# Gating the expert rows inside the loop and adding them to the output by the scatter

### What is the reference?

```python
x = x + ga * attention(layernorm(x) * (1 + ca) + sa)      # x: 8 x 256 x 128
h = layernorm(x) * (1 + cb) + sb                          # 2048 tokens of 128
probs, idx = top_k(softmax(h @ Wr + br), 2)               # 2 of 8 experts
probs = probs / probs.sum(axis=-1, keepdims=True)
y = relu(layernorm(relu(h @ W1[e] + b1[e])) @ W2[e] + b2[e])
y = layernorm(y, g2[e], be2[e])                           # be2: shift of the expert
x = x + gb * sum over the token's two experts of gate[e] * y
```

### Which lines change?

- The gather brings, beside the row and gb, the two gates of the token. VectorE picks the gate of each slot (four tiles at a time, `slot_gates`) and multiplies it into the reciprocal deviation (`gated`), which the last operation of a tile applies.
- The scatter adds to the output in DRAM instead of writing to a buffer. Ahead of it the residual with the shift is stored to the output. The shift is computed ahead of the loop, by one matmul a group.
- Two rows of one token come from different experts and could meet, so SyncE permits scatters (`may_send`): at the first tile of another expert only when the scatter before has landed, else when the one before that with its semaphore has. GpSimd also waits for the scatter two before.
- The loads, the combination and the stores behind the loop are gone.
- Ahead of the loop GpSimd takes over three of the W2 scalings from ScalarE, the table of experts from VectorE, and an addition of the shift sb, which an accumulating DMA did before. W1 has six buffers instead of four.
- The output has 256 spare rows, into which padding slots scatter, and which are cut off on return.

```diff
@@ sync @@
+            def may_send(t):
+                need = sp.value_load(gotab[0:1, t:t + 1], min_val=16, max_val=16 * (2 + NS // U))
+                sp.wait_ge(s_res[(t - 1) % U], need)
+                sp.sem_inc(go, 1)
...
+                if t == WS - 1:
+                    sp.wait_ge(etab_ok, 2)
+                    residual_out(0)
+                    residual_out(1)
+                if t == WS:
+                    residual_out(2)
+                    residual_out(3)
+                for n in range(1, NS):
+                    if GO[n] == t:
+                        may_send(n)
 
             for u in range(U):
-                sp.wait_ge(s_res[u], 16 * len(range(u, NS, U)))
-            for g in range(G):
-                for k in (1, 0):
-                    sp.dma_start(Y[:, k, g * TG:(g + 1) * TG, :],
-                                 results[k * T + g * TG * P:k * T + (g + 1) * TG * P, :]
-                                 .rearrange("(t p) d -> p t d", p=P)).then_inc(s_y[k][g], 16)
-            for b in range(B):
-                sp.wait_ge(f_out, b + 1)
-                sp.dma_start(out_v[:, b * C:(b + 1) * C, :], xn[:, b * C:(b + 1) * C, :]).then_inc(s_out, 16)
-            sp.wait_ge(s_out, 16 * B)
+                sp.wait_ge(s_res[u], 16 + 16 * len(range(u, NS, U)))
@@ gpsimd @@
             def send(t):
-                gp.indirect_dma_start(results, bass.IndirectOffsetOnAxis(into[:, t:t + 1], 0),
-                                      yo[:, t % U, :], None).then_inc(s_res[t % U], 16)
+                gp.indirect_dma_start(out, bass.IndirectOffsetOnAxis(into[:, t:t + 1], 0),
+                                      yo[:, t % U, :], None, compute_op=ALU.add).then_inc(s_res[t % U], 16)
...
             for t in range(NS):
                 if t + AHEAD < NS:
                     if t + AHEAD >= UX:
                         gp.wait_ge(l_yb, t + AHEAD - UX + 1)
                     gather(t + AHEAD)
                 gp.wait_ge(l_yb, t + 1)
+                if t >= 1:
+                    gp.wait_ge(go, t)
+                if t >= 2:
+                    gp.wait_ge(s_res[(t - 2) % U], 32 + (t - 2) // U * 16)
                 send(t)
@@ vector @@
+            def slot_gates(t):
+                n = min(UG, NS - t)
+                for i in range(t, t + n):
+                    ve.wait_ge(s_xg[i % UX], i // UX * 16 + 16)
+                me.then(v.tensor_tensor(gs2[:, 0:n, :], XG[:, t % UX:t % UX + n, D:D + TOP], rankmask[:, t:t + n, :], ALU.mult))
+                v.tensor_tensor(num[:, t:t + n], gs2[:, 0:n, 0], gs2[:, 0:n, 1], ALU.add).then_inc(num_ok, 1)
...
+            def gated(t):
+                ve.wait_ge(num_ok, t // UG + 1)
+                ve.wait_ge(l_rstd, t + 2)
+                v.tensor_tensor(rg[:, t % U:t % U + 1], rss[:, (t + 1) % U, 0:1], num[:, t:t + 1], ALU.mult).then_inc(l_gate, 1)
+
             def finished(t):
                 ve.wait_ge(l_yg, t + 1)
-                ve.wait_ge(l_rstd, t + 2)
+                ve.wait_ge(l_gate, t + 1)
                 if t >= U:
-                    ve.wait_ge(s_res[t % U], t // U * 16)
-                v.scalar_tensor_tensor(yo[:, t % U, :], yr[:, t % U, :], rss[:, (t + 1) % U, 0:1],
-                                       XG[:, t % UX, D:2 * D], ALU.mult, ALU.mult).then_inc(l_yb, 1)
+                    ve.wait_ge(s_res[t % U], 16 + t // U * 16)
+                v.scalar_tensor_tensor(yo[:, t % U, :], yr[:, t % U, :], rg[:, t % U:t % U + 1],
+                                       XG[:, t % UX, D + TOP:HW], ALU.mult, ALU.mult).then_inc(l_yb, 1)
```

More of the change, by code:

```diff
@@ L40 @@
 AHEAD = 14
-WS = 4
+WS = 6
+HW = 2 * D + TOP
 YB = (4, 5, 2)
 EL = 1
+WP = 3
+SHB = (6, 0, 4, 5)
+UG = 4
+GO = tuple(min(NS - 1, (77 + 114 * t // 10) // 10) for t in range(NS))
 D1 = D + 1
@@ L63 @@
 K_CTR = K_B + B
-K_N = K_CTR + P
+K_MSK = K_CTR + P
+K_GO = K_MSK + NT
+K_N = K_GO + NS
 A_C, A_MOD, A_N = 0, B, B + 6 * D
@@ L106, in constants @@
     c[:, K_T:K_T + NS] = np.arange(NS)
-    c[:, K_SP:K_SP + NS] = TOP * T - (T - 1) + P * np.arange(NS)[None, :] + np.arange(P)[:, None]
+    c[:, K_SP:K_SP + NS] = T - (T - 1) + P * (np.arange(NS)[None, :] % 2) + np.arange(P)[:, None]
+    c[:, K_MSK:K_MSK + NT] = np.arange(P)[:, None] // E == np.arange(NT)[None, :]
+    c[:, K_GO:K_GO + NS] = 16 + 16 * (np.maximum(np.arange(NS) - 1, 0) // U)
     c[:, K_CTR:K_CTR + P] = np.eye(P) - 1.0 / D
@@ L113, in constants, with build @@
     return c.astype(np.float32)
-def build(nc, x, packa, packb, packl, rowpack, b2, bo, br, W1, W2, g2, be2, const, out, modrows, hrows, results):
+def build(nc, x, packa, packb, packl, rowpack, b2, bo, br, W1, W2, g2, be2, const, out, modrows, hrows):
     ctx = ExitStack()
@@ L136, in build @@
         spare = cst[:, K_SP:K_SP + NS]
+        tilemask, base = cst[:, K_MSK:K_MSK + NT], cst[:, K_GO:K_GO + NS]
         X = sb("X", [P, NT, D])
@@ L159, in build @@
         g2b = sb("g2b", [P, E, D])
-        be2s = sb("be2s", [E, D])
-        be2g = sb("be2g", [E, B, D])
+        be2t = sb("be2t", [P, D])
+        gw = sb("gw", [P, NT, TOP, E])
         G2 = sb("G2", [P, NT, E])
-        GT = sb("GT", [E, T])
+        GT = sb("GT", [P, P])
         b1x = sb("b1x", [96, P], BF16)
@@ L181, in build @@
         rowt = sb("rowt", [96, 3, 2, D])
-        MB = sb("MB", [P, B, 3, D])
+        MB = sb("MB", [P, B, 4, D])
         st = sb("st", [P, NT, 6])
@@ L192, in build @@
         AD = sb("AD", [P, B, 2, D])
+        be2x = AD[:, :, :, :]
         mx8 = sb("mx8", [P, B, 8])
@@ L207, in build @@
         VT = sb("VT", [P, B, DK])
-        H2 = sb("H2", [P, NT, D])
+        H2x = sb("H2x", [P, NT, D + TOP])
+        H2, gate = H2x[:, :, 0:D], H2x[:, :, D:D + TOP]
         x1T = X[:, :, :]
@@ L226, in build @@
             "p (j n) -> p j n", j=NT * TOP)
-        tw, toki = sb("tw", [P, 3, NS]), sb("toki", [P, NS], U32)
+        tw, toki = sb("tw", [P, 1, NS]), sb("toki", [P, NS], U32)
         token = sb("token", [P, NS], U32)
@@ L230, in build @@
         dm, ed, e1 = (sb(n, [P, NT]) for n in ("dm", "ed", "e1"))
-        gate = sb("gate", [P, TOP, NT])
         Mb = sb("Mb", [P, NT, E], BF16)
@@ L235, in build @@
         cmpl = sb("cmpl", [P, E, E])
-        cmps = sb("cmps", [1, NS, E - 1])
-        etab = sb("etab", [1, NS], I32)
+        rankmask = sb("rankmask", [P, NS, TOP])
+        gs2, num = sb("gs2", [P, UG, TOP]), sb("num", [P, NS])
+        cmps = sb("cmps", [1, E - 1, NS])
+        etabf, edge = sb("etabf", [1, NS]), sb("edge", [1, NS])
+        etab, gotab = (sb(n, [1, NS], I32) for n in ("etab", "gotab"))
         reuse = QK[:, :, :, :].rearrange("p b c n -> p (b c n)")
@@ L250, in build @@
         rss = sb("rss", [P, U, 2])
[L251 removed]
+        rg = sb("rg", [P, U])
         ps = ctx.enter_context(nc.psum_tensor("ps", [P, 8, 512], F32))
@@ L257, in build @@
         s_pl, s_b2, s_w2, s_g2 = sem("s_pl"), sem("s_b2"), sem("s_w2"), sem("s_g2")
-        s_modw, s_modr = sem("s_modw"), [sem(f"s_modr{n}") for n in range(3)]
+        s_modw, s_modr = sem("s_modw"), [sem(f"s_modr{n}") for n in range(4)]
         s_h, off_ok = sem("s_h"), sem("off_ok")
@@ L286, in build @@
         l_m, l_m2, l_v, l_var, l_aggr, l_std, l_rstd = (sem(n) for n in ("l_m", "l_m2", "l_v", "l_var", "l_aggr", "l_std", "l_rstd"))
-        l_y, l_yrelu, l_yst, l_yg, l_yb = (sem(n) for n in ("l_y", "l_yrelu", "l_yst", "l_yg", "l_yb"))
+        l_y, l_yrelu, l_yst, l_yg, l_yb, l_gate = (sem(n) for n in ("l_y", "l_yrelu", "l_yst", "l_yg", "l_yb", "l_gate"))
         s_res = [sem(f"s_res{u}") for u in range(U)]
-        s_y = [[sem(f"s_y{k}{g}") for g in range(G)] for k in range(TOP)]
-        f_gate, f_sum, f_out, s_out = sem("f_gate"), sem("f_sum"), sem("f_out"), sem("s_out")
-        dm_ok, gt_mm, gt_cp, sh_mm, sh_ok = (sem(n) for n in ("dm_ok", "gt_mm", "gt_cp", "sh_mm", "sh_ok"))
+        dm_ok, gt_mm, gt_cp, sh_mm, sh_ok, num_ok = (sem(n) for n in ("dm_ok", "gt_mm", "gt_cp", "sh_mm", "sh_ok", "num_ok"))
+        be2_ok, h2_add, g2_ok, nt_ok, go, s_base = (sem(n) for n in ("be2_ok", "h2_add", "g2_ok", "nt_ok", "go", "s_base"))
         class Steps:
@@ L311, in build @@
         x_v = x.rearrange("b (c p) d -> p (b c) d", p=P)
-        out_v = out.rearrange("b (c p) d -> p (b c) d", p=P)
+        out_v = out[0:T, :].rearrange("(t p) d -> p t d", p=P)
         def experts(kind, t):
@@ L344, in _, with residual_out @@
             sp.wait_ge(s_modw, 16)
-            for n, k in enumerate((0, 1, 3)):
+            for n, k in enumerate((0, 1, 3, 2)):
                 sp.dma_start(MB[:, :, n, :], modrows[:, k, :].rearrange("(a b) d -> a b d", a=1).broadcast_to([P, B, D])).then_inc(s_modr[n], 16)
-            sp.dma_start(hrows.rearrange("(b s) d -> b s d", b=B),
-                         modrows[:, 2:4, :].rearrange("b (a k) d -> b a (k d)", a=1).broadcast_to([B, S, 2 * D])).then_inc(s_pre, 16)
-            sp.dma_start(be2s[:, :], be2).then_inc(s_b2, 16)
+                if n == 1:
```

(173 more changed lines are left out.)

13 lines of the change are left out of this document (7 added, 6 removed).

### What does the profiler show before the change?

How to read it: one execution, slowest core, us unless ns; L and a number is a source line. 1 busy time by engine, 2 the same in 40 slices (tenths; PEclk the granted TensorE clock), 3 DMA queues, 4 the chain that set the end, 5 groups by cost and what they waited for, 6 DMA issues and landing times.

```text
span 188.8 us, 4685 instructions
## 1 busy us (share of the span) xinstructions
PE 165.1 (87%) x1246; PEld 146.7 (78%) x1246; DVE 153.5 (81%) x633; ACT 132.9 (70%) x390; POOL 98.1 (52%) x112
## 2 busy tenths in 40 slices
PE   0689999989999988999999999999999999849800
PEld 0367887879986537999999999999999999736700
DVE  0689998969689996599998999899989998962394
ACT  3425565695799993688887888888878888641650
POOL 5024004734073067777877778777777777550000
PEclk9999999999999985999999999999999999985555
DMA  5899388670049238776576766666756661103954
GB/s 180 300 276 290 84 202 246 200 211 10 0 43 153 30 103 287 201 221 204 194 208 183 210 181 211 179 184 179 214 188 181 168 198 55 49 28 118 268 156 139
DMA packets 26690, 31.76 MB, mean 168 GB/s; under 512 B 2601, under 2 KB 18257, under 8 KB 26666
## 3 DMA queue, kind: packets, MB, share of 16 engines
q1 hardware_dynamic: 21434, 22.75, 41.9%
q0 software_dynamic: 5232, 8.72, 18.5%
HBM read 26.79 MB, written 6.77 MB: 178 GB/s over the span
## 4 chain that ended last, share of the span: by engine, by line
PE 73%; DVE 12%; DMA 6%; issue 3%; ACT 2%; POOL 2%; DVEq 1%; SPq 1%; POOLq 0%; ACTq 0%
PE ps L1237 19%; PE ps L1246 17%; PE ps L1231 5%; PE ps L1283 4%; DMA X<-x 4%; PE ps L1226 4%; PE ps L1051 4%; PE ps L1090 3%; PE ps L1122 2%; DVE QK L1014 2%; PE ps L1252 2%; PE ps L1081 2%; PE ps L1074 2%; PE ps L1037 2%; DMA wide<-hrows,token 2%
## 5 line engine op out<-in xcount | busy, mean ns | idle before, releaser
L437 POOL DMA_INDIRECT wide<-hrows,token x39 | 38.1, 976 | 19.9 <-issue 10.4
L440 POOL DMA_INDIRECT results<-AD,into x39 | 39.2, 1006 | 14.7 <-issue 9.2
L1237 PE MATMUL ps<-QK,w1s 128*128 128x128 f32 x312 | 42.8, 282 | 0.0
L1237 PEld LDWEIGHTS ps<-QK,w1s 128*128 128x128 f32 x312 | 41.5, 198 | 1.3 <-issue 0.2
L1246 PE MATMUL ps<-w2x,QK 128*128 x312 | 41.3, 275 | 0.0
L1246 PEld LDWEIGHTS ps<-w2x,QK 128*128 128x128 f32 x312 | 38.0, 191 | 0.0
L595 ACT ACTIVATE QK<-ps 128x512 f32<-128x512 f32 x39 | 23.3, 597 | 10.0 <-PE ps L1237 10.0
L609 ACT ACTIVATE QK<-QK 128x512 f32<-128x512 f32 x39 | 24.5, 628 | 0.0
L940 DVE TENSOR_TENSOR QK<-QK 128x256 f32<-128x256 f32 x39 | 16.4, 419 | 1.8 <-ACT QK L609 1.8
L925 DVE BATCH_NORM_STATS2 yst<-TTx 128x6 f32<-128x128 f32 x39 | 11.5, 294 | 5.0 <-ACT TTx L599 0.9
L1231 PE MATMUL ps<-oneb,b1x 96*128 x39 | 15.4, 394 | 0.0
(11 more groups left out here) (195 smaller groups left out, 331.1 us busy)
## 6 DMA issues: line engine op xcount, KB each, us to landing
w1s<-W SPq DMA_DIRECT2D x39, 256.0 KB
hrows<-modrows SPq DMA_DIRECT2D x1, 2048.0 KB
QK<-results SPq DMA_DIRECT2D x8, 256.0 KB, 5.7
MB<-modrows SPq DMA_DIRECT2D x3, 512.0 KB, 7.3
X<-x SPq DMA_DIRECT2D x4, 256.0 KB, 7.2
hrows<-H POOLq DMA_DIRECT2D x4, 256.0 KB, 5.9
out<-xn SPq DMA_DIRECT2D x8, 128.0 KB, 1.8
cst<-const SPq DMA_DIRECT2D x1, 979.0 KB, 7.2
```

Source lines behind the costliest of these rows:

```text
L437: gp.indirect_dma_start(XG[:, t % UX, :], None, hrows, bass.IndirectOffsetOnAxis(token[:, t:t + 1], 0)).then_inc(s_xg[t % UX], 16)
L440: gp.indirect_dma_start(results, bass.IndirectOffsetOnAxis(into[:, t:t + 1], 0), yo[:, t % U, :], None).then_inc(s_res[t % U], 16)
L1237: ins = mm(ps[:, t % 2, c * P:(c + 1) * P], w1s[:, t % WS, c * P:(c + 1) * P], xT[:, t % 2, :], start=False, stop=c == FC - 1, skip_group_ ...
```

### How long did it take before?

| what | value |
|---|---|
| median of three runs | 191.59 us |
| profiled execution's own time | 190.58 us |
| its span, first to last instruction | 188.8 us |
| mean granted TensorE clock | 0.927 |
| PE busy | 165.1 us (87%) |
| DVE busy | 153.5 us (81%) |
| ACT busy | 132.9 us (70%) |
| POOL busy | 98.1 us (52%) |

### What did the forecast say?

TensorE was taken to set the loop's pace, with nothing overlapping behind it. Span 188.8 - 16 + 1 + 3 + 1 + 1.5 gave near 179, the time 181, taken as 180 us, range 175 to 186.

### Faster or slower?

Slower: a run takes 13.2% more time than it did.

The changed kernel takes 217.76 us (median of four, 215.01 to 218.70), the kernel before, on the same chips, 190.88 us. Two of the four, at 218.35 and 218.70, count as slow executions, so the ratio, 1.132 with an interval of 1.117 to 1.146, comes from the other two (215.01 and 217.18, mean 216.1). The profiled execution took 215.01 us, its span is 213.1 us.

What follows compares the result with a forecast made beforehand.

Steps and rivals of the forecast that it cites:

- kept GpSimd at 2.5 us a tile: In the loop, GpSimd lags at about 2.5 us a tile while gathers and scatters alternate, catching up when gathers are out.
- The landing term: Scatters landed in 2.2 to 4.3 us as plain writes; one that adds must also read, allowed 1 us more.
- 1.5 us for the ordering, at the end: Scatters held until earlier ones land: with two in flight GpSimd catches up more slowly, costing 1.5 us at the end.
- The strongest way to the other side: Adding scatters and permits at 2.9 us a tile on GpSimd delay output buffers: about 200 us; slower by over 1%: 0.04.
- took off 16 us: Behind the loop, all after the last scatter's landing goes; span would end near 172.5 instead of 188.8, up to 16 us.
- 0.2 us more work a tile: VectorE's gate work in the loop: 2.11 to 2.31 us a tile, 2.35 to 2.4 with handovers, about 3 us over 39 tiles.
- The front: Ahead of the loop, new GpSimd work and the shift on TensorE and VectorE, partly hidden by a gather wait: 1 us.

### Why was the prediction wrong?

The prediction was 180 us with 0.93 for faster; measured were 217.76 us against 190.88. What it foresaw of the gain was real in kind: with scatters that only write, without ordering and without the gate work on VectorE, the kernel took 184.89 us. What its sum left out was that a scatter which adds occupies GpSimd longer.

**Main cause: the adding scatter makes GpSimd the slowest engine of the loop.** The forecast added 1 us to the landing of a scatter and kept GpSimd at 2.5 us a tile, the pace of plain scatters. That step failed. The adding scatter holds GpSimd 1.59 us instead of 0.99. With the gather and two gaps of 0.30 that is 0.99 + 0.30 + 1.59 + 0.30 = 3.18 us a tile, more than the 2.5 us in which a tile is finished on average, as long as gathers alternate with scatters. With only the adding taken out of the changed kernel it took 194.79 us instead of 217.76 (between profiled executions 195.01 instead of 215.01). With the adding put into the kernel before, and the filling of the buffer that it needs, that took 211.26 in its one run instead of 191.25. The landing term was itself right: 3.2 to 5.0 us instead of 2.2 to 4.3.

**The backlog becomes stalls through SyncE.** The scatters are ordered by permits that SyncE gives between its W1 loads. It can't issue a load while it waits for a scatter to land. In the changed kernel it waited 59.0 us for scatters; twice TensorE then stood waiting for W1, 5.3 us together, and after the longer wait it ran a tile at a granted clock of 0.50. The forecast had 1.5 us for the ordering, at the end; that step failed too. With adding scatters and no ordering (each rank of a token in a row of its own) the kernel took 203.57 us in one run, with a span of 201.7 against 213.1: ordering cost 11.4 us, or 13.5 counted from the loop's start. With plain scatters the same ordering cost 1.8 us (194.79 against 193.02), and from the loop's start 0.1. Each of the two makes the other dearer. How the 11 to 14 us divide between the permits and GpSimd's own wait for the scatter two before wasn't tried apart.

**The strongest way to the other side was the right mechanism at too low a price and chance.** It said that at 2.9 us a tile on GpSimd the loop would wait for its buffers, and gave 200 us. The pace was 3.18, the kernel with adding and no ordering took 203.57 us with 3.5 us of VectorE's waits for such buffers, and in the kernel before with an adding scatter those waits were 11.8 us. It had no price for the stalls of SyncE.

**The end: all work behind the scatters did go, but GpSimd's drain took its place.** The forecast let the span end 3 us after the last scatter's issue and so took off 16 us. With plain scatters, SyncE had seen everything landed 2.4 us after the last issue, yet the span went on until 8.3 us after it. GpSimd's closing drain lasts 8.3 us there. Why it takes so long stays open. The kernel before has the same drain of 8.0 us, from 169.1 to 177.1, hidden behind the loads and the combination (instructions of the closing line, kernel before):

```profile
L118 POOLq DRAIN  x1: 7977/7977/7977, 169.1 to 169.1; - x1
```

The part behind the last tile is 8.6 us instead of 19.7, a gain of 11. In the changed kernel the backlog turns this into a loss: 22.2 us.

**VectorE: the size of the work was right, what it costs was not.** The forecast had 0.2 us more work a tile. VectorE's busy time went from 2.1 us to 2.3 a tile (a tile has 20 matmuls; 27.43 us of VectorE for 260 of them without the gate, 28.13 us for 241 with it, is 2.11 and 2.33 us a tile). But it took this to be caught mostly by the idle time that VectorE had, and expected a tile in 2.35 to 2.4. It came to 2.50 on average. The new work goes almost wholly on top: with it (plain scatters, no ordering) the loop took 105.4 us, without it 96.7, which is 0.22 us a tile: 8.7 us instead of 3. With it the chain that ended last alternates between VectorE and ScalarE in the loop; without it the chain stays on TensorE. So VectorE's idle time is time in which it waits for others within a tile; that this is why the new work could not fill it is a reading of the chain, no run took it apart.

**The front: 4 to 7 us instead of 1.** The loop starts at 75.7 in the changed kernel and at 77.1 to 79.1 in the four kernels made from it, against 71.8. So the front differs by up to 3.4 us among kernels that have nearly the same one, and differences of that size between their times prove nothing about the loop. Some of the loss is VectorE's routing. Its first operation on the gates took 0.20 us before and takes 1.15 now. The timeline of the changed kernel, GpSimd and VectorE:

```profile
54.19 3.71 POOL L483 TENSOR_TENSOR H2x<-H2x,MB 128x512 f32<-128x512 f32 x3 [0.44 <-ACT H2x L603]
...
54.51 1.15 DVE L933 TENSOR_SCALAR e<-ed 128x16 f32<-128x16 f32 x1
```

It runs while GpSimd does its new additions, three in 3.71 us. In the kernel with plain scatters and no ordering GpSimd's four additions ran from 51.96 to 56.74. There this operation came after them and took 0.16 us, and three others of VectorE's that came within them took 1.17, 1.16 and 1.07 us, where each takes 0.29 in the kernel before (timeline of VectorE there):

```profile
52.21 1.17 DVE L889 TENSOR_TENSOR sc<-eq,cst 128x128 f32<-128x128 f32 x1
53.41 1.16 DVE L890 SCALAR_TENSOR_TENSOR score<-eq,sc 128x128 f32<-128x128 f32 x1
...
55.82 1.07 DVE L894 TENSOR_TENSOR Mb<-score,best 128x128 bf16<-128x128 f32 x1
57.15 0.16 DVE L926 TENSOR_SCALAR e<-ed 128x16 f32<-128x16 f32 x1
```

The Trainium skill's page "SBUF — State Buffer" (section "SBUF: two separate sides") says that GpSimd and VectorE share one pair of ports as an exclusive lock, which VectorE takes in a two-port mode or, while GpSimd's instruction reads SBUF, with two inputs from SBUF, and that the later one fully blocks until the instruction of the other ends. The traces agree with it: these lengths are about that of one of GpSimd's additions (1.24 us). No run here put the additions elsewhere, so how much of the front's loss they make is not shown. In the changed kernel, from the routing's first maximum to the row numbers went 10.6 us instead of 7.9, and from there to the tokens 8.6 instead of 7.4, with three matmuls for the shift among those of the slot table. A further 0.6 us passes up to the loop's first bias matmul.

**The sum by parts**, in spans from 188.8: without adding and ordering, front +5.3, loop +8.2, end -11.1, together +2.3, which is 191.1. The adding then gives +10.6 (201.7) and the ordering on top +11.4 (213.1), with its front 2.1 earlier, its loop 6.5 longer and its end 7.0 longer.

### What carries over to other kernels?

An indirect scatter that adds is dearer for the engine that issues it than one that writes, 1.59 against 0.99 us for 128 rows of 512 bytes here. Before using one, add up the issuing engine's time per tile, not only the landing. Ordering by "wait until that one has landed" was cheap here while the issuer kept up (0.1 us from the loop's start) and dear once it didn't (13.5), with another engine's loads behind the wait. And work behind a loop may be hiding GpSimd's drain, 8.0 to 8.3 us here: what its removal is worth is only what stands above that drain.

### What did the runs show of the hardware that was not expected?

- GpSimd's drain at the end of the program lasts 8.0 to 8.3 us in the kernels with plain scatters, and ends 7.7 to 8.1 us after the last scatter's start, although that has landed after 2.4 us (185.2 against the drain's end at 190.9). With adding scatters it ends 7.0 us after the last one's start in the changed kernel and 8.2 in the kernel before.
- An adding scatter's issue is 0.6 us longer, and the queue of GpSimd's DMAs carried 7,744 packets instead of the 3,376 of the same kernel with plain scatters, for the same 7.84 MB (queue rows of the page: packets, MB, share of 16 engines; first the changed kernel, then the same with plain scatters):

```profile
q0 software_dynamic: 7744, 7.84, 22.8%
```

```profile
q0 software_dynamic: 3376, 7.84, 14.4%
```

- The Trainium skill's page "DMA: Bandwidth & Descriptors" (section "SWDGE vs HWDGE vs iDMA") states that accumulating in a DMA is possible only for DMAs issued by GpSimd. No run here tried another engine; by the page, the adding scatter could not be moved off the engine that it overloads.
